# A decoder kernel's group loop: last pair's keys drained by ScalarE, attention scores and the first output sum reordered, new PSUM bank table

## The diff under test

- Keys of the last pair (`k3`) are moved from DVE, where they came between `maxima(0)` and `shifted(0)`, to ACT, after `queries(g, 3)`.
- On PE, `max_scores(0)` goes ahead of `queries(g, 3)`, and `scores(g, 3)` ahead of the transposes into `cxT`.
- On DVE, `heb_sum(g, g + 1, 0)` goes ahead of `decayed(g, 3)`, and `heb_norm(g + 1, 0)` comes right behind `decayed(g, 3)`, where it stood behind `heb_sum(g, g + 1, 1)`.
- `JOBS` is written out in the new order, and about a quarter of the jobs have another bank.
- The two loops over `placed_queries` are written out, in the same order. In the scatters (`row_out`) only blank lines differ.

```diff
 JOBS: 
-  ... qs0 qs1 qs2 qs3 k2 q3 mx0i0 mx0i1 mx0i2 mx0i3 k3 v0 mT0 ...   wo0 cxT at3r0 at3r1 xo0 ...
+  ... qs0 qs1 qs2 qs3 k2 mx0i0 mx0i1 mx0i2 mx0i3 q3 k3 v0 mT0 ...   wo0 at3r0 at3r1 cxT xo0 ...
-BANK = dict(zip(JOBS, map(int, ("02741562074615437176437051634027021345762136524105472354502136527412560736125073"
-                            "52042071463703310625701"))))
+BANK = dict(zip(JOBS, map(int, ("02741063574615437167436051340271021345762136524105472354502631507412562736125073"
+                            "52047310263714702625701"))))
@@ ACT
+            def keys(g, p):
+                drain(g, f"k{p}", kT[:, p, :], ACT.Identity, bias=bg_qk[:, PAIRS + p:PAIRS + p + 1])
...
                 queries(g, 3)
+                keys(g, 3)
                 exps(0)
@@ DVE
                 keys(g, 2)
                 maxima(0)
-                keys(g, 3)
                 shifted(0)
...
                 normalise(3)
+                heb_sum(g, g + 1, 0)
                 decayed(g, 3)
-                heb_sum(g, g + 1, 0)
+                heb_norm(g + 1, 0)
                 dve.wait_ge(xab_ready, g + 1)
...
                 heb_sum(g, g + 1, 1)
-                heb_norm(g + 1, 0)
                 heb_sum(g, g + 1, 2)
@@ PE
                 keys(g, 2)
+                max_scores(0)
                 queries(g, 3)
-
-                max_scores(0)
                 keys(g, 3)
...
                 heb_out(g, 0)
+                scores(g, 3)
                 b = take(pe, g, "cxT")
...
                 done(ins, "cxT")
-                scores(g, 3)
                 drained(pe, g, "cxT")
```

More of the change, by code:

```diff
@@ L60 @@
 JOBS = (
[L61 to L70, removed]
[6 rows of a table added]
+).split()
 NB = 8
-BANK = dict(zip(JOBS, map(int, ("02741562074615437176437051634027021345762136524105472354502136527412560736125073"
-                            "52042071463703310625701"))))
+BANK = dict(zip(JOBS, map(int, ("02741063574615437167436051340271021345762136524105472354502631507412562736125073"
+                            "52047310263714702625701"))))
 NTH = {name: sum(BANK[m] == BANK[name] for m in JOBS[:n]) for n, name in enumerate(JOBS)}
@@ L633, in _ @@
                 queries(g, 2)
-                for c in range(0, XC, 2):
-                    placed_queries(g, c)
+                placed_queries(g, 0)
+                placed_queries(g, 2)
                 queries(g, 3)
+                keys(g, 3)
                 exps(0)
@@ L1208, in _ @@
                 keys(g, 1)
-                for c in range(1, XC, 2):
-                    placed_queries(g, c)
+                placed_queries(g, 1)
+                placed_queries(g, 3)
                 keys(g, 2)
                 maxima(0)
-                keys(g, 3)
                 shifted(0)
```

## What the kernel has to compute

```python
x = _layernorm(x + attn(x))      # layer norms, potentials and a continued-fraction scan, q/k/v with 8 heads of 64,
                                 # decaying Hebbian memory, w_out, gelu feed-forward 128 -> 512 -> 128
x = _layernorm(x + xattn(x, ctx, ctx, mask))   # 16 heads of 8, softmax over 128 context rows, Wo
x = _layernorm(x + ffn(x))       # router over 8 experts, top 2, gelu 128 -> 512 -> 128
```

```python
W = decay * W + ETA * (k_t[..., :, None] * v_t[..., None, :])
o = jnp.einsum('bhd,bhde->bhe', q_t, W)
```

## Where the time went without the edit

| | |
|---|---|
| median of 3 runs | 878.06 us (876.41 to 880.12) |
| profiled execution | 875.73 us, span 873.9 us |
| TensorE matmul busy | 658.5 us, 75% |
| VectorE busy | 542.4 us, 62% |
| ScalarE busy | 372.6 us, 43% |
| GpSimd busy | 367.2 us, 42% |
| chain that ended last | PE 46%, DVE 21%, issue 12%, POOL 10%, ACT 5% |

### One profiled run, no edit

How to read it: one execution, slowest core, us unless ns; L and a number is a source line. 1 busy time by engine, 2 the same in 40 slices (tenths; PEclk the granted TensorE clock), 3 DMA queues, 4 the chain that set the end, 5 groups by cost and what they waited for, 6 DMA issues and landing times.

```text
span 873.9 us, 21485 instructions
## 1 busy us (share of the span) xinstructions
PE 658.5 (75%) x6159; PEld 476.7 (55%) x6160; DVE 542.4 (62%) x1733; ACT 372.6 (43%) x790; POOL 367.2 (42%) x514
## 2 busy tenths in 40 slices
PE   4425897887888888888878888888772999999800
PEld 1222644744744753653753654664561999989700
DVE  3585567568578577677577676776763444444344
ACT  2002163364354354354444443535421556555455
POOL 2524172353254155056056047037133455545555
PEclk9556999999999999999999999999995999999955
DMA  7500000000000000000000001000113222222153
GB/s 256 193 0 13 1 32 8 2 25 12 0 19 19 0 19 19 0 19 19 0 19 19 0 3 35 0 0 31 29 73 90 62 65 62 64 60 63 51 169 120
DMA packets 45527, 36.43 MB, mean 42 GB/s; under 512 B 20058, under 2 KB 39451, under 8 KB 45248
## 3 DMA queue, kind: packets, MB, share of 16 engines
q1 hardware_dynamic: 37312, 23.09, 9.5%
q0 software_dynamic: 4608, 9.59, 3.3%
q10 hardware_dynamic: 3584, 3.48, 1.2%
HBM read 23.35 MB, written 12.76 MB: 41 GB/s over the span
## 4 chain that ended last, share of the span: by engine, by line
PE 46%; DVE 21%; issue 12%; POOL 10%; ACT 5%; DMA 3%; SPq 2%; DVEq 1%; POOLq 0%; ACTq 0%
PE bank L1494 10%; PE bank L1788 8%; PE bank L1779 8%; PE bank L1531 5%; POOL rstd L768 4%; ACT mix L568 3%; DVE stats L1061 3%; PE bank L1639 2%; DVE xn L1070 2%; PE bank L1579 2%; DVE negmax L1177 2%; PE bank L1652 2%; PE bank L1621 2%; POOL expert_in L798 2%; DVE hT L1110 2%
## 5 line engine op out<-in xcount | busy, mean ns | idle before, releaser
L765 POOL TENSOR_SCALAR vare<-mv 128x1 f32<-128x1 f32 (+1 forms) x112 | 25.5, 227 | 292.9 <-DVE mv L1066 290.6
L856 POOL DMA_INDIRECT expert_out<-xa,home x72 | 80.0, 1111 | 81.6 <-DVE xa L1369 43.9
L669 ACT ACTIVATE hT<-bank,qT 128x128 f32<-128x128 f32 x288 | 81.7, 369 | 63.3 <-PE bank L1779 62.1
L568 ACT ACTIVATE mix<-bank 128x512 f32<-128x512 f32 x128 | 66.1, 603 | 63.1 <-PE bank L1639 63.1
L1788 PE MATMUL bank<-w_t,hT 128*128 x576 | 80.6, 283 | 3.9 <-ACT hT L669 3.9
L798 POOL DMA_INDIRECT expert_in<-xb_rows,slot_u x72 | 73.9, 1026 | 22.4 <-issue 17.3
L1177 DVE TENSOR_REDUCE negmax<-bank 128x4 f32<-128x512 f32 x128 | 79.3, 682 | 4.7 <-PE bank L1621 4.0
L1779 PE MATMUL bank<-xnT,qT 128*128 128x128 f32 x576 | 79.9, 283 | 0.2
L1110 DVE TENSOR_TENSOR hT<-bank,decay 128x512 f32<-128x512 f32 x72 | 46.4, 686 | 53.6 <-PE bank L1531 53.6
L1494 PE MATMUL bank<-xqT,w_qkv 128*128 128x512 f32 x144 | 72.8, 623 | 5.1 <-DVE x L1166 5.1
L1788 PEld LDWEIGHTS bank<-w_t,hT 128*128 128x128 f32 x576 | 69.8, 191 | 6.4 <-issue 4.9
(11 more groups left out here) (289 smaller groups left out, 1377.1 us busy)
## 6 DMA issues: line engine op xcount, KB each, us to landing
xn<-expert_in SPq DMA_DIRECT2D x72, 64.0 KB
mix<-expert_out SPq DMA_DIRECT2D x8, 512.0 KB, 4.0
ctxT<-in_ctxT SPq DMA_DIRECT2D x9, 256.0 KB
w_t<-in_w_t ACTq DMA_DIRECT2D x1, 2064.0 KB, 8.1
xT_all<-in_xT SPq DMA_DIRECT2D x4, 512.0 KB, 5.7
x_all<-in_x SPq DMA_DIRECT2D x4, 512.0 KB, 9.1
w_t<-in_w_t SPq DMA_DIRECT2D x1, 2048.0 KB, 7.6
expert_in<-xb_rows,slot_u POOLq DMA_INDIRECT x72
```

The costliest lines, as they stand in the source:

```text
L568: nc.scalar.activation(dst, src_ap, func, scale=scale, **kw).then_inc(free[BANK[name]], 1)
L669: ins = nc.scalar.activation(hx[n][:, c, :], bank[2 + n][:, c * P:(c + 1) * P], ACT.Gelu, bias=w1c[n][:, FF + c:FF + c + 1])
L856: nc.gpsimd.indirect_dma_start(ys[:, :], bass.IndirectOffsetOnAxis(ap=home[:, n, 0:1].bitcast(U32), axis=0), ysb[n % UNROLL], None).then_i ...
```

## Timing with the edit

Run time went down by 1.5%.

The changed kernel takes 864.52 us, the median of 4 runs (862.23 to 869.55), beside 879.09 us for the kernel before in 4 runs (876.41 to 880.48). The ratio is 0.9845, with a 95% interval of 0.9819 to 0.9871, so 14.6 us less. The forecast was 868.5 us.

What follows compares the result with a forecast made beforehand. The prediction took the chain of waits through VectorE at the attention's tail as the bound: about 1.3 us a turn over 8 turns, 10 us in all, nothing at the start, giving 868.5 us, range 862.5 to 874.5.

Steps and rivals of the forecast that it cites:

- The middle, counted as nothing: Middle of the turn: no term given; the prediction places the change only at the attention's tail and the turn's start.
- The tail, 1.3 us a turn: Tail of the attention, chain through VectorE: new order saves about 1.3 us a turn, 10 us in all.
- the first Hebbian sum: VectorE, attention tail: the sum moves into idle time, its input already waiting; worth about 0.9 us a turn.
- the earlier scores: TensorE, attention tail: sequence 3's scores ahead of the cxT transposes come 0.5 us earlier, of 0.60 shown.
- the step that failed: Attention tail: cxT copy and first xo product come later but are ready by 436.2, before VectorE wants them.
- the normalisation, said to cancel: VectorE, attention tail: 0.32 us comes ahead of the residuals but leaves the later unbroken stretch, so it cancels.
- The start, nothing: Turn's start: keys' move takes 0.74 us off VectorE, but the shift needs TensorE's turned maxima; counted as nothing.
- TensorE's wait: Turn's start: the 0.92 us wait before the values product merely moves ahead of the maxima products.
- The maxima themselves: Turn's start, before the shift: the maxima start 0.4 us earlier with the last keys on ScalarE.
- The way to slower: Turn's start: delayed maxima products cost 1.8 us a turn, 14.5 against 10 gained, 882 us; chance of slower 0.05.
- its condition: Turn's start, TensorE: maxima products still wait for placed queries, so a whole wide product lands before the turned maxima.
- its price: Turn's start: 1.12 us for the wide product, 0.7 for second maxima product waiting on ScalarE; 1.8 us a turn.

## Afterwards

### Why the prediction was right on the time and wrong on where it comes from

**Main cause.** The change takes 2.07 us off each undisturbed turn of the group loop (one without a stretch of low TensorE clock between 27 and 60 us into it), 68.17 to 66.10. About 1.1 us of it is the bank table in the middle of the turn, and 0.9 to 1.0 us the new order of the tail. Four bank numbers alone brought the kernel before from 880.0 to 870.6 us and its turn from 68.17 to 67.10, and with the tail's order alone put back the changed kernel rose from 864.5 to 871.5 us and its turn from 66.10 to 67.13. Eight turns would give 16.6 us. The lower level of TensorE's clock takes about 4 back in the profiled execution: turn 8 took 68.13 us with a long stretch of it, turn 7 67.24 with a shorter one, and turn 1, where the low stretch lasted 6.8 us and before 3.4, gained 1.3 where 2.07 was due. At the loop's end 12.6 us are left, and the span is 12.9 us shorter.

**The middle, counted as nothing: wrong.** The prediction looked at the bank table only around the first maxima and at the tail. It passed over the second quarter of the third sequence's cross-attention scores, which went from bank 2 to bank 0, one of 20 jobs out of 103 with another bank (a fifth, not the quarter named with the change). That single number, alone in the kernel before, took 0.84 us off each turn, 6.7 us over eight; the medians fell by 10.2 us (879.8 to 869.6). The trace before showed the two waits, 0.71 us ahead of those scores and 0.73 us ahead of the first Hebbian scores, the second with a releaser's name and the first only as "issue". Both were bank waits, and the table says which job each waited for.

**The tail, 1.3 us a turn: right in its mechanism, too large.** The prediction's terms, 0.9 for the first Hebbian sum and 0.5 for the earlier scores, add up to 1.4, not the 1.3 it gives. The first Hebbian sum did move into VectorE's idle time, 0.98 us. The scores of the last sequence came forward by 0.44 us, said 0.5. But the step that failed is that the copy of the turned cross-attention output (`cxT`) and the first product made of it (`xo`) would be ready before VectorE wants them: VectorE waited 0.30 us for that product. And the normalisation, said to cancel, costs 0.34 us ahead of the residuals, of which 0.12 comes back behind them; there the normalisation of the second sum now has to wait 0.15 us for GpSimd's scale. So 0.98 and 0.44, less 0.30 and 0.34, is 0.78 us at the residuals, and with the 0.12 behind them 0.90 us over the tail.

**The start, nothing: right, for half the reason.** The prediction said that the keys moved off VectorE save nothing, since the shift waits for TensorE's turned maxima. These came 24.71 us into the turn in both kernels. TensorE's wait did move ahead of the maxima products, 0.62 us. The maxima themselves didn't start 0.4 us earlier, since their products waited for the placed queries' eviction. With the keys back on VectorE and the old order an undisturbed turn was the same, 66.15 us.

**The way to slower: its condition came true, its price didn't.** The maxima products did wait for the placed queries, and the wide product of the last queries landed between them and the turned maxima. But it filled time: before, TensorE had idled 0.92 us there ahead of the values product, and after it doesn't idle. The second maxima products came without a wait for ScalarE: the last keys' eviction (399.22 us, 0.69 us long) ends before they start at 400.40.

**The clock: not foreseen.** With the sizes that the runs showed, 1.1 and 0.9 us, the sum would have been 16 us; the prediction had 0 and 1.3, so 10. The measured difference of medians, 14.6 us, lies 2 under the 16.6 of eight undisturbed turns. The kernel before seems to lose to the clock too: its profiled execution, 875.73 us, is among its fastest and has no low stretch in the score stage of turns 2 to 8, while its median is 879 to 880 us. That the range of 862.5 to 874.5 us held the time is in part luck: 864.5 us is 2 us from its lower end, over half of the gain came from a place that was counted as nothing, and the clock took a part back.

**What stays open.** Which turns lose the clock isn't settled. The changed kernel with the old head order took 860.2 us, 4.3 less than the changed kernel on another occasion, with equal undisturbed turns and no such stretch from turn 2 to 8; the changed kernel with the four middle banks put back took 879.6 us and had one in every turn from 2 to 8. The executions of one and the same kernel differ in this way as well: of 13 of the kernel before on one chip, the four fastest (875.7 to 876.3 us) had a mean granted clock of 0.922 to 0.924, and the three slowest (883.5 to 884.9 us) 0.900 to 0.905. So time and clock go together with nothing changed in the code, but no run changed the clock's behaviour by itself.

### What to carry to other kernels

Where jobs share a ring of buffers by a hand-made table, write down for each job which earlier job must be drained first, before and after, and look at every job where that changes, wherever the diff's words point: one number was worth 0.84 us a turn here, some 7 us. A wait that the profile calls "issue" ahead of a product may be such a buffer. Compare undisturbed turns of a loop first and turns with a low clock apart from them, since a gain of 2 us a turn can be hidden in some turns by a clock loss of 1 to 2 us.

### What the runs showed of the hardware

The granted clock fell within a loop of equal turns, in some turns and not in others. Where its stretch lay decides its price. At a turn's ends, where GpSimd and VectorE carry the chain, it cost nothing: turn 3 of the kernel before, with the clock at 0.50 in its first 3.6 us, took 68.15 us, and turns 4 to 8, without a low stretch, 68.14 to 68.21. In the score stage a stretch of 3 to 4 us near 29 us into the turn cost 1.1 to 1.4 us, one near 40 us 0.4 to 0.7, and one of 6 to 7 us near 30 us 2.0 to 2.4. One near 57 us cost 0.4.

Ahead of the long stretch in turn 8 of the changed kernel, shown above, TensorE had pauses of 0.77 and 0.65 us, and was then busy without a break for the microsecond before the clock fell. But turn 5 had pauses of 0.75 and 0.65 us at the same place and kept its clock, so pauses alone don't tell the two apart. The Trainium skill, "TensorE: Matmul & The Clock Gate", section "A second HAM failure mode: psum-queue depth-cycling", describes a clock that swings between its two levels when TensorE pauses often for short times between groups of products. The trace agrees that no long pause is needed for the clock to fall: from 598 us to the fall at 605 us in turn 8 no pause was longer than 0.77 us. That such pauses suffice it doesn't show, as turn 5 had them too.
